# The last row group in one piece: 512 columns a matmul and transfers of 1 MB and 512 KB, in place of two halves with ever smaller transfers

## The chip, the cores and the metric

One Trainium2 chip, one core. The metric is the device time in microseconds (us) of one execution. The profile comes from one more execution of the same program, taken by the hardware profiler.

## What is computed

A small network is run over 1024 rows with two 5128-wide inputs per row, which hold zeros and ones in float32. The wide product with `W_ft` is nearly all of the work; the three layers behind it are tiny.

```python
INPUTS = 5128; L1, L2, L3 = (128, 32, 32)
w = w_in @ W_ft + b_ft                 # (1024, 5128) @ (5128, 128)
b = b_in @ W_ft + b_ft
l0 = us * concatenate([w, b], axis=1) + them * concatenate([b, w], axis=1)
l0 = clip(l0, 0.0, 1.0)
l1 = clip(l0 @ W1 + b1, 0.0, 1.0)      # 256 -> 32
l2 = clip(l1 @ W2 + b2, 0.0, 1.0)      # 32 -> 32
return l2 @ Wo + bo                    # 32 -> 1
```

## The kernel before

**Layout.** The features are the partitions: 5120 of them make 40 tiles of 128, and 8 are left over (they and the bias go through one small matmul, `begin_sums`). The columns are rows of the batch: a group is 256 rows, that is `GC` = 512 columns (both inputs), and there are four groups. A tile of a group is 128 partitions x 512 columns, 256 KB. Sums of one group stand in one PSUM bank of `ft`, 128 x 512.

**The ring.** `x_ring` holds one whole group, 40 tiles or 10 MB, as five slots of 8 tiles (2 MB). SyncE (SP) issues all loads of x. It waits in `slot_free` until the contents of the slot have been converted and checked, and then issues the same slot of the next group.

**Three engines read each piece that lands.** VectorE (DVE) casts it into `x_unit` for TensorE, in units of 1024 columns (`convert`, L378, five buffers). ScalarE (ACT) sums the low 16 bits of every element (`sum_low`, L248): if they are not all zero, a general path at the end does the work again in float32, which these inputs never need. TensorE (PE) multiplies each tile twice, with the high part and with the low part of the weights (`multiply`, L273 and L274).

**The head.** When a group's sums are done, DVE makes `l0` from them in four steps (`mix`: L393, L395, L398, L402). PE and DVE then alternate through three small layers: `layer` 0 (L295), `clip_l1` (L407), `layer` 1 (L299), `clip_l2` (L412), `layer` 2 (L302), `copy_y` (L417). The head of one group is woven into the next group at fixed places: `mix` after the fourth unit, the layers on PE after units 5, 9 and 13, the clips on DVE after units 7, 11 and 15. Both engines run their instructions in the written order, so DVE stands still at a clip until PE has come to that layer.

**The last group** is written out apart. Its 256 rows are treated as two halves of 128 rows (256 columns), which stand one after the other in memory (`x_last`), so it has 80 half tiles of 128 KB. They come in 13 transfers cut at

```python
CUTS = (0, 16, 32, 40, 48, 56, 62, 67, 71, 74, 76, 78, 79, 80)
```

that is, two of 2 MB, three of 1 MB, and then 768 KB down to 128 KB. Each half tile is two matmuls of 256 columns. The first half finishes earlier, and its head is woven into the second half; the second half's head is what is left at the very end, at half the width. Then SP stores `out`.

Of the kernel before, what the change touches and what calls it, by code (L numbers as in the profile page):

```python
# [30 lines left out]
FULL = GROUPS - 1  # L31
HR = GR // 2
HC = GC // 2
# [6 lines left out]
UNITS = TILES // UT  # L40
SLOT_UNITS = T // UT
# [3 lines left out]
STREAMS = FULL + 2  # L45

HT = 2 * T
CUTS = (0, 16, 32, 40, 48, 56, 62, 67, 71, 74, 76, 78, 79, 80)  # L50
# [3 lines left out]
def half_units():  # L54

    out = []
    for k, (a, b) in enumerate(PIECES):
        n = -(-(b - a) // (2 * UT))
        step = -(-(b - a) // n)
        out += [(s, min(s + step, b), k) for s in range(a, b, step)]  # L60
    return out


HALF_UNITS = half_units()
FIRST_HALF = sum(b <= TILES for _, b, _ in HALF_UNITS)

HEAD_AT = ((4, 6, 8), (3, 5, 7))
MIX_AFTER = (3, 1)
CLIP_AFTER = ((6, 8), (4, 6, 8))
CHECKED_FIRST = 6  # L70
CHECKS = CHECKED_FIRST + (FULL - 1) * SLOTS + len(PIECES)

# [10 lines left out]
FIRST = list(zip(FIRST_CUTS, FIRST_CUTS[1:]))  # L83
W_CUTS = (0, 8, 40)
# [3 lines left out]
def build(nc, x_main, x_last, x_rem, w_main, small, biases, sides, out):  # L88
    with ExitStack() as ctx:
# [22 lines left out]
        ones_row = sb("ones_row", [1, GR])  # L112
# [11 lines left out]
        ft = ctx.enter_context(nc.psum_tensor("ft", [P, STREAMS, GC], F32))  # L124
# [47 lines left out]
        def _(sp):  # L172
            def slot_free(r, c):
                sp.wait_ge(converted, UNITS * (r - 1) + SLOT_UNITS * (c + 1))
                sp.wait_ge(checked, CHECKED_FIRST - SLOTS + SLOTS * (r - 1) + c + 1)
# [19 lines left out]
            sp.wait_ge(y_ready, STREAMS)  # L195
# [4 lines left out]
            with sp.If(general != 0):  # L200
                halves = x_last.rearrange("p (h t n) -> p h t n", h=2, n=HC)
# [4 lines left out]
                with sp.Fori(1, FULL) as g:  # L206
# [5 lines left out]
                for c in range(SLOTS):  # L212
                    sp.wait_ge(again_used[c], FULL)
                    for h in range(2):
                        sp.dma_start(x_full[:, c, :, HC * h:HC * h + HC],
                                     halves[:, h, T * c:T * c + T]).then_inc(again_landed[c], 16)
                sp.wait_ge(y_ready, STREAMS + GROUPS)
# [19 lines left out]
        def _(act):  # L237
# [17 lines left out]
            with act.Fori(1, FULL) as r:  # L255
                for c in range(SLOTS):
                    i = SLOTS * (r - 1) + CHECKED_FIRST + c
                    act.wait_ge(x_landed[c], 16 * r)
                    act.wait_ge(checked, i - min(c, 1))
                    sum_low(c % 2, T * GC * c, T * GC * (c + 1), low_sums[:, bass.ds(i, 1)])  # L260
            for k, (a, b) in enumerate(PIECES):
                i = CHECKS - len(PIECES) + k
                act.wait_ge(piece_landed[k], 16)
                act.wait_ge(checked, i - min(k, 1))
                sum_low(k % 2, HC * a, HC * b, low_sums[:, i:i + 1])

        @block.tensor
        def _(pe):
            def multiply(bank, n, buf, w0, tiles, cols, stop):
                x = x_unit[:, buf, 0:tiles * cols].rearrange("p (t n) -> p t n", t=tiles)  # L270
                pe.wait_ge(converted, n + 1)
                for t in range(tiles):
                    nc.tensor.matmul(bank, w_high[:, w0 + t], x[:, t], start=False, stop=False)  # L273
                    mm = nc.tensor.matmul(bank, w_low[:, w0 + t], x[:, t], start=False,  # L274
                                          stop=stop and t == tiles - 1)
                mm.then_inc(unit_used, 1)

            def begin_sums(bank, g, a=0, b=GC):

                rows = slice(32 * g, 32 * g + REM + 1)  # L280
                nc.tensor.matmul(bank, small_sb[rows, WR_AT:WR_AT + L1], xr_sb[rows, a:b], start=True, stop=False)  # L281

            def add_bias(i, n):
                nc.tensor.matmul(head_sums(i, n), head_bias[i], ones_row[:, 0:n // Q], start=True, stop=False)  # L284

            def layer(i, s, n):

                m = n // Q
                sums = head_sums(i, n)
                if i == 0:  # L290
                    pe.wait_ge(l0_ready, s + 1)
                    for q in range(Q):
                        for side in range(2):
                            x = l0[:, side, 0:n].rearrange("p (h q r) -> p h q r", q=Q, r=HR // Q)[:, :, q]
                            mm = nc.tensor.matmul(sums[L2 * q:L2 * q + L2], w1[side], x, start=False, stop=side == 1)  # L295
                    mm.then_inc(h1_done, 1)
                if i == 1:
                    pe.wait_ge(l1_ready, s + 1)
                    nc.tensor.matmul(sums, w2_sb[:, :], l1[:, 0:m], start=False, stop=True).then_inc(h2_done, 1)  # L299
                if i == 2:  # L300
                    pe.wait_ge(l2_ready, s + 1)
                    nc.tensor.matmul(sums, wo_sb[:, :], l2[:, 0:m], start=False, stop=True).then_inc(hy_done, 1)  # L302
# [3 lines left out]
            for g in range(FULL):  # L306
                begin_sums(ft[:, g], g)
            for h in range(2):
                begin_sums(half_bank(h), FULL, HC * h, HC * h + HC)
            for u in range(UNITS):  # L310
                if u % (WT // UT) == 0:
                    pe.wait_ge(w_split, 2 * (u // (WT // UT)) + 2)
                multiply(ft[:, 0], u, u % BUFFERS, UT * u, UT, GC, u == UNITS - 1)
# [3 lines left out]
            with pe.Fori(1, FULL) as r:  # L317
                for u in range(UNITS):
# [12 lines left out]
            last = STREAMS - 1  # L331
            pe.wait_ge(y_ready, last)
            for i in range(3):
                add_bias(i, HR)
            layer(0, last, HR)
            pe.wait_ge(low_maxed, 1)
            nc.tensor.matmul(low_total, low_max[:, :], ones_col[:, :], start=True, stop=True).then_inc(low_totalled, 1)
            layer(1, last, HR)
            layer(2, last, HR)

            pe.wait_ge(redo_known, 1)
            with pe.If(pe.value_load(redo[:, :], min_val=0, max_val=1) != 0):
                for g in range(GROUPS):
                    begin_sums(ft[:, g], g)
                with pe.Fori(0, GROUPS) as g:
# [6 lines left out]
                    for i in range(3):  # L352
                        add_bias(i, GR)
                        layer(i, g + STREAMS, GR)

        @block.vector
        def _(dve):
# [22 lines left out]
            def mix(i, s, bank, row, n):  # L380

                halves = n // HR

                def rows(ap):
                    return ap.rearrange("p (h s r) -> p h s r", h=halves, s=2)

                def side(k):
                    one = ut[:, k, bass.ds(row, n)].rearrange("p (h s r) -> p h s r", h=halves, s=1)
                    return one.to_broadcast([P, halves, 2, HR])

                us, them = rows(by_us[:, 0:2 * n]), rows(by_them[:, 0:2 * n])
                if i == 0:
                    nc.vector.tensor_tensor(us, rows(bank), side(0), ALU.mult).then_inc(mix_step, 1)  # L393
                if i == 1:
                    nc.vector.tensor_tensor(them, rows(bank), side(1), ALU.mult).then_inc(mix_step, 1)  # L395
                if i == 2:
                    dve.wait_ge(mix_step, 3 * s + 2)
                    nc.vector.tensor_tensor(rows(mixed[:, 0:2 * n]), us, them[:, :, ::-1], ALU.add).then_inc(mix_step, 1)  # L398
                if i == 3:
                    dve.wait_ge(mix_step, 3 * s + 3)  # L400
                    to = l0[:, :, 0:n].rearrange("p s (h r) -> p h s r", h=halves)
                    nc.vector.tensor_scalar(to, rows(mixed[:, 0:2 * n]), 0.0, 1.0, ALU.max,  # L402
# [125 lines left out]
```

## Time and profile before

| what | us |
|---|---|
| median of 3 runs (123.24 to 123.77) | 123.57 |
| the profiled execution's own time | 123.22 |
| its span, first to last instruction | 121.4 |
| what lies around the span | 1.8 |

The mean TensorE clock granted over the span is 0.99 of full speed. Engines do not block each other unless a semaphore says so, and an engine's idle time costs nothing by itself: what counts is which wait ends last. In the rows further down a line such as L273 is a line of the kernel before; `<-` behind a bracket names what ended an idle stretch.

### The profile page before, as it was taken

The numbers are of one execution on the slowest core, as the hardware profiler recorded it, in microseconds if no ns is written. First come the engines' busy times: TensorE is split into PE (matmuls) and PEld (weight loads), VectorE is DVE, ScalarE is ACT, GpSimd is POOL, SyncE is SP. The second block draws the span as 40 slices with busy tenths as digits, with TensorE's granted clock in tenths as the row PEclk, the third lists the DMA queues.
The fourth block names the chain that finished last, engine by engine and source line by source line (L and its number), as shares of the span: only waits on it lengthen the run. The fifth ranks groups of instructions, "written<-read, shape, count | busy, mean of one in ns | idle before, by whom it ended". The sixth has DMA issues, their size and how long they took to land.

```text
span 121.4 us, 1596 instructions
## 1 busy us (share of the span) xinstructions
PE 94.7 (78%) x542; PEld 71.6 (59%) x542; DVE 77.4 (64%) x154; ACT 77.2 (64%) x59; POOL 4.7 (4%) x15
## 2 busy tenths in 40 slices
PE   0005991888886987999996979999879799899951
PEld 0003760555544865676574756766759598888940
DVE  2444082999999987457265983572759756835551
ACT  0432062966967749687695796976967899995000
POOL 1410600000000000000000000000000000000000
PEclk9999999999999999999999999999999999999996
DMA  3999999999999999999999999999999999970000
GB/s 81 424 407 402 453 432 432 432 432 421 426 432 410 426 407 432 432 432 426 432 421 432 432 432 432 426 432 426 426 432 402 421 423 407 399 249 1 0 0 9
DMA packets 4691, 44.85 MB, mean 369 GB/s; under 512 B 550, under 2 KB 939, under 8 KB 1867
## 3 DMA queue, kind: packets, MB, share of 16 engines
q1 hardware_dynamic: 4472, 44.57, 87.5%
q10 hardware_dynamic: 212, 0.19, 0.7%
q8 instruction: 4, 0.07, 0.2%
q14 instruction: 3, 0.02, 0.1%
HBM read 44.75 MB, written 0.00 MB: 369 GB/s over the span
## 4 chain that ended last, share of the span: by engine, by line
DMA 66%; PE 16%; DVE 7%; issue 7%; SPq 2%; ACT 0%; ACTq 0%; DVEq 0%
DMA x_ring<-x_main 49%; DMA x_ring<-x_last 17%; PE ft L273 7%; PE ft L274 6%; DVE x_unit L378 3%; PE bc L284 1%; PE bc L299 1%; SPq L181 1%; PE bc L295 1%; DVE mixed L398 1%; DVE by_us L393 1%; SPq L180 1%; DVE by_them L395 1%; DVE w_low L372 0%; PE bc L302 0%
## 5 line engine op out<-in xcount | busy, mean ns | idle before, releaser
L248 ACT ACTIVATE low_copy<-x_ring 128x4096 uint8<-128x4096 uint16 (+7 forms) x29 | 74.1, 2555 | 29.8 <-DMA x_ring<-x_main 27.3
L273 PE MATMUL ft<-x_unit,w_high 128*128 128x512 f32 (+1 forms) x200 | 71.2, 371 | 12.6 <-DVE x_unit L378 12.4
L274 PE MATMUL ft<-x_unit,w_low 128*128 128x512 f32 (+1 forms) x200 | 67.5, 352 | 0.0
L378 DVE CAST x_unit<-x_ring 128x1024 fp32r<-128x1024 f32 (+3 forms) x84 | 51.0, 662 | 21.0 <-DMA x_ring<-x_main 18.7
L273 PEld LDWEIGHTS ft<-x_unit,w_high 128*128 128x128 f32 x200 | 38.4, 192 | 26.8 <-DVE x_unit L378 9.2
L274 PEld LDWEIGHTS ft<-x_unit,w_low 128*128 128x128 f32 x200 | 38.5, 193 | 4.2
L281 PE MATMUL ft<-xr_sb,small_sb 9*128 9x512 f32 (+1 forms) x10 | 2.1, 947 | 10.3 <-DMA xr_sb<-x_rem 10.3
L281 PEld LDWEIGHTS ft<-xr_sb,small_sb 9*128 9x128 f32 x10 | 1.2, 311 | 10.5 <-issue 10.3
L372 DVE TENSOR_TENSOR w_low<-w_sb,w_cut 128x512 fp32r<-128x512 f32 x10 | 6.8, 685 | 0.0
L368 DVE TENSOR_SCALAR w_cut<-w_sb 128x512 uint32<-128x512 uint32 x10 | 4.2, 421 | 3.0 <-DMA w_sb<-w_main 3.0
L248 ACT ACTIVATION_READ_ACCUMULATOR low_copy<-x_ring 128x1 f32 (+1 forms) x29 | 5.4, 187 | 0.0
L284 PE MATMUL bc<-ones_row,bias_sb 1*128 1x64 f32 (+3 forms) x30 | 5.2, 260 | 0.0
L284 PEld LDWEIGHTS bc<-ones_row,bias_sb 1*128 1x128 f32 (+1 forms) x30 | 3.3, 148 | 3.1 <-issue 2.1
L407 DVE TENSOR_SCALAR l<-bc 128x64 f32<-128x64 f32 (+1 forms) x5 | 1.1, 212 | 5.6 <-PE bc L295 5.6
L371 DVE CAST w_high<-w_cut 128x512 fp32r<-128x512 f32 x10 | 4.3, 429 | 0.3
L412 DVE TENSOR_SCALAR l<-bc 128x64 f32<-128x64 f32 (+1 forms) x5 | 1.1, 212 | 5.3 <-PE bc L299 5.3
L393 DVE TENSOR_TENSOR by_us<-ft,ut 128x512 f32 (+2 forms) x5 | 2.9, 580 | 1.9 <-PE ft L274 1.9
L248 ACT ACT_TABLE_LOAD x1 | 1.3, 1283 | 3.8 <-issue 3.8
L417 DVE COPY y_sb<-bc 4x64 f32 (+2 forms) x5 | 1.0, 200 | 3.6 <-PE bc L302 3.6
L398 DVE TENSOR_TENSOR mixed<-by_us,by_them 128x512 f32<-128x512 f32 (+1 forms) x5 | 2.9, 586 | 0.2
L395 DVE TENSOR_TENSOR by_them<-ft,ut 128x512 f32 (+2 forms) x5 | 2.9, 575 | 0.0
L295 PE MATMUL bc<-l,small_sb 128*32 128x64 f32 (+1 forms) x80 | 2.1, 216 | 0.9 <-DVE l L402 0.9
(22 smaller groups left out, 15.2 us busy)
## 6 DMA issues: line engine op xcount, KB each, us to landing
x_ring<-x_main SPq DMA_DIRECT2D x14, 2048.0 KB, 20.7
x_ring<-x_last SPq DMA_DIRECT2D x2, 2048.0 KB, 20.5
x_ring<-x_last SPq DMA_DIRECT2D x3, 1024.0 KB, 18.5
x_ring<-x_main SPq DMA_DIRECT2D x2, 1024.0 KB, 10.0
w_sb<-w_main SPq DMA_DIRECT2D x1, 2048.0 KB, 11.5
x_ring<-x_last SPq DMA_DIRECT2D x1, 768.0 KB, 20.0
x_ring<-x_last SPq DMA_DIRECT2D x1, 640.0 KB, 17.1
w_sb<-w_main SPq DMA_DIRECT2D x1, 512.0 KB, 3.9
```

Source lines behind the costliest of these rows:

```text
L248: nc.scalar.activation(low_copy[:, buf, 0:b - a], low, ACT.Copy, accum_out=place).then_inc(checked, 1)
L273: nc.tensor.matmul(bank, w_high[:, w0 + t], x[:, t], start=False, stop=False)
L274: mm = nc.tensor.matmul(bank, w_low[:, w0 + t], x[:, t], start=False, stop=stop and t == tiles - 1)
L284: nc.tensor.matmul(head_sums(i, n), head_bias[i], ones_row[:, 0:n // Q], start=True, stop=False)
L295: mm = nc.tensor.matmul(sums[L2 * q:L2 * q + L2], w1[side], x, start=False, stop=side == 1)
L368: nc.vector.tensor_scalar(w_cut[:, i % 2].bitcast(U32), w.bitcast(U32), HIGH_BITS, None, ALU.bitwise_and).then_inc(w_masked, 1)
L371: nc.vector.tensor_copy(high, w_cut[:, i % 2]).then_inc(w_split, 1)
L372: nc.vector.tensor_tensor(low, w, w_cut[:, i % 2], ALU.subtract).then_inc(w_split, 1)
L378: nc.vector.tensor_copy(x_unit[:, buf, 0:b - a], x_ring[:, a:b]).then_inc(converted, 1)
L393: nc.vector.tensor_tensor(us, rows(bank), side(0), ALU.mult).then_inc(mix_step, 1)
L395: nc.vector.tensor_tensor(them, rows(bank), side(1), ALU.mult).then_inc(mix_step, 1)
L398: nc.vector.tensor_tensor(rows(mixed[:, 0:2 * n]), us, them[:, :, ::-1], ALU.add).then_inc(mix_step, 1)
```

## The change

The special treatment of the last group goes away. `x_last`, the halves and their PSUM banks are dropped; the last group has the same memory layout as the others, its PE part is one more turn of the loop, and its DVE part is written out with the same units of 1024 columns (two tiles of 512). Only its transfers are cut finer: eight of 4 tiles (1 MB) and four of 2 tiles (512 KB). In addition the last 2 MB slot of the two groups in the middle is loaded and checked as two transfers of 1 MB (`PARTS`). Group 0 keeps its cuts. The remaining head at the end is that of the whole group, 512 columns wide.

```diff
-FULL = GROUPS - 1
+LAST = GROUPS - 1
-HC = GC // 2
-CUTS = (0, 16, 32, 40, 48, 56, 62, 67, 71, 74, 76, 78, 79, 80)
+CUTS = (0, 4, 8, 12, 16, 20, 24, 28, 32, 34, 36, 38, 40)
 PIECES = list(zip(CUTS, CUTS[1:]))
-HEAD_AT = ((4, 6, 8), (3, 5, 7))
-MIX_AFTER = (3, 1)
-CLIP_AFTER = ((6, 8), (4, 6, 8))
+UNIT_TILES = [(a, a + UT) for a in range(0, TILES, UT)]
+HEAD_AT = (5, 9, 13)
+CLIP_AFTER = (7, 11, 15)
+PART_CUTS = (0, 8, 16, 24, 32, 36, 40)
+PARTS = list(zip(PART_CUTS, PART_CUTS[1:]))
...
@@ SP
-            for r in range(1, FULL):
-                for c in range(SLOTS):
-                    slot_free(r, c)
-                    sp.dma_start(x_full[:, c], x_main[r, :, T * c:T * c + T]).then_inc(x_landed[c], 16)
-            held = -1
+            for r in range(1, LAST):
+                for c, (a, b) in enumerate(PARTS):
+                    tiles_free(r, b)
+                    sp.dma_start(x_ring[:, GC * a:GC * b],
+                                 x_main[r, :, a:b].rearrange("p t n -> p (t n)")).then_inc(x_landed[c], 16)
             for k, (a, b) in enumerate(PIECES):
-                if (b - 1) // HT > held:
-                    held = (b - 1) // HT
-                    slot_free(FULL, held)
-                sp.dma_start(x_ring[:, HC * a:HC * b],
-                             x_last[:, HC * a:HC * b]).then_inc(piece_landed[k], 16)
+                tiles_free(LAST, b)
+                sp.dma_start(x_ring[:, GC * a:GC * b],
+                             x_main[LAST, :, a:b].rearrange("p t n -> p (t n)")).then_inc(piece_landed[k], 16)
...
@@ PE
-            with pe.Fori(1, FULL) as r:
-                for u in range(UNITS):
-                    multiply(ft[:, r], UNITS * r + u, u % BUFFERS, UT * u, UT, GC, u == UNITS - 1)
-                    if u in (5, 9, 13):
-                        add_bias((u - 5) // 4, GR)
-                        layer((u - 5) // 4, r - 1, GR)
-
-            for j, (a, b, _) in enumerate(HALF_UNITS):
-                h = a // TILES
-                multiply(half_bank(h), UNITS * FULL + j, j % BUFFERS, a - h * TILES, b - a, HC, b % TILES == 0)
-                if j - h * FIRST_HALF in HEAD_AT[h]:
-                    i = HEAD_AT[h].index(j - h * FIRST_HALF)
-                    add_bias(i, (GR, HR)[h])
-                    layer(i, FULL - 1 + h, (GR, HR)[h])
+            with pe.Fori(1, GROUPS) as r:
+                for u in range(len(UNIT_TILES)):
+                    multiply(ft[:, r], len(UNIT_TILES) * r + u, u % BUFFERS, u)
+                    if u in HEAD_AT:
+                        add_bias(HEAD_AT.index(u))
+                        layer(HEAD_AT.index(u), r - 1)
...
@@ DVE, last group
+            for u, (a, b) in enumerate(UNIT_TILES):
+                for k, (begin, end) in enumerate(PIECES):
+                    if begin < b and a < end:
+                        dve.wait_ge(piece_landed[k], 16)
+                convert(len(UNIT_TILES) * LAST + u, u % BUFFERS, GC * a, GC * b)
+                of_group_before(LAST - 1, u)
+            dve.wait_ge(unit_used, len(UNIT_TILES) * GROUPS)
+            for i in range(4):
+                mix(i, LAST, LAST)
```

On SP's queue the loads of x behind group 0 stand so before (sizes are partitions x elements; 128x4096 is 2 MB):

```order
L186 DMA x_ring<-x_main 128x4096 x10
L192 DMA x_ring<-x_last 128x4096 x2
L192 DMA x_ring<-x_last 128x2048 x3
L192 DMA x_ring<-x_last 128x1536
L192 DMA x_ring<-x_last 128x1280
L192 DMA x_ring<-x_last 128x1024
L192 DMA x_ring<-x_last 128x768
L192 DMA x_ring<-x_last 128x512 x2
L192 DMA x_ring<-x_last 128x256 x2
```

And so now, where L170 is the loop over `PARTS` and L174 that over `PIECES`:

```order
L170 DMA x_ring<-x_main 128x4096 x4
L170 DMA x_ring<-x_main 128x2048 x2
L170 DMA x_ring<-x_main 128x4096 x4
L170 DMA x_ring<-x_main 128x2048 x2
L174 DMA x_ring<-x_main 128x2048 x8
L174 DMA x_ring<-x_main 128x1024 x4
```

The same bytes come in 24 transfers in place of 23, none of them under 512 KB.

On DVE the second part of the last group stands so before, from the end of the first half (its `mix`) on:

```order
L393 TENSOR_TENSOR by_us<-ft,ut 128x256
L395 TENSOR_TENSOR by_them<-ft,ut 128x256
L398 TENSOR_TENSOR mixed<-by_us,by_them 128x256
L402 TENSOR_SCALAR l<-mixed 128x2x128
L378 CAST x_unit<-x_ring 128x1024 x2
L378 CAST x_unit<-x_ring 128x768
L407 TENSOR_SCALAR l<-bc 128x32
L378 CAST x_unit<-x_ring 128x768 x2
L412 TENSOR_SCALAR l<-bc 128x32
```

In its place stands now, from the clip of the second layer of the group before to the end's `mix`:

```order
L372 TENSOR_SCALAR l<-bc 128x64
L342 CAST x_unit<-x_ring 128x1024 x4
L376 COPY y_sb<-bc 4x64
L342 CAST x_unit<-x_ring 128x1024 x4
L355 TENSOR_TENSOR by_us<-ft,ut 128x512
L357 TENSOR_TENSOR by_them<-ft,ut 128x512
L360 TENSOR_TENSOR mixed<-by_us,by_them 128x512
L364 TENSOR_SCALAR l<-mixed 128x2x2x128
```

The head in the middle of the group is gone, and the one `mix` at the end works on 512 columns. On PE the head at the end has moved from behind written-out code to directly behind the loop's branch:

```order
L251 MATMUL ft<-x_unit,w_low 128x512
L290 REGISTER_ALU
L290 COMPARE_AND_BRANCH
L260 MATMUL bc<-ones_row,bias_sb 128x64 x2
L260 MATMUL bc<-ones_row,bias_sb 4x64
L270 MATMUL bc<-l,small_sb 32x64 x8
```

Here L251 is the last matmul of the last unit and L260 the biases of the final head, whose matmuls are 64 columns wide where they were 32.

## Rows read from the trace of the kernel before

**Rows 1.** The page: span, slices of the DMA, share of the chain that ended last

```profile
span 121.4 us, 1596 instructions
DMA  3999999999999999999999999999999999970000
DMA 66%; PE 16%; DVE 7%; issue 7%; SPq 2%; ACT 0%; ACTq 0%; DVEq 0%
```

**Rows 2.** Stretches: length, busy PE PEld DVE ACT POOL, PEclk, DMA share, GB/s

```profile
70.00:94.40 24.40, 22.21 (x122) 16.64 (x122) 15.42 (x28) 18.56 (x10) 0.00 (x0) 1.00 1.01 427
98.00:102.00 4.00, 4.00 (x33) 3.60 (x31) 2.09 (x5) 3.92 (x6) 0.00 (x0) 1.00 0.98 408
104.00:107.00 3.00, 2.68 (x22) 2.48 (x21) 2.66 (x6) 3.00 (x7) 0.00 (x0) 1.00 1.02 396
```

**Rows 3.** SP's queue over time: start, length, of the third and the last transfer

```profile
78.72 0.33 SPq L192 DMA_DIRECT2D x_ring<-x_last  x1
94.48 2.39 SPq L192 DMA_DIRECT2D x_ring<-x_last  x1
```

**Rows 4.** DMA issues: KB, us from issue to landing, of those two

```profile
x_ring<-x_last SPq DMA_DIRECT2D x1, 1024.0 KB, 18.4
x_ring<-x_last SPq DMA_DIRECT2D x1, 128.0 KB, 15.3
```

**Rows 5.** DVE over time, start of the last group: start, length, idle before

```profile
84.73 2.50 DVE L378 CAST x_unit<-x_ring 128x1024 fp32r<-128x1024 f32 x4 [1.26 <-DMA x_ring<-x_main]
89.53 2.50 DVE L378 CAST x_unit<-x_ring 128x1024 fp32r<-128x1024 f32 x4 [2.31 <-DMA x_ring<-x_last]
91.95 0.68 DVE L393 TENSOR_TENSOR by_us<-ft,ut 128x512 f32<-128x512 f32 x1
...
94.43 1.90 DVE L378 CAST x_unit<-x_ring 128x1024 fp32r<-128x1024 f32 x3
97.23 0.23 DVE L407 TENSOR_SCALAR l<-bc 128x64 f32<-128x64 f32 x1 [0.91 <-PE bc L295]
```

**Rows 6.** ACT over time: checks of 2 MB, 1 MB and 512 KB

```profile
94.42 3.62 ACT L248 ACTIVATE low_copy<-x_ring 128x4096 uint8<-128x4096 uint16 x1 [1.18 <-DMA x_ring<-x_last]
...
102.16 1.91 ACT L248 ACTIVATE low_copy<-x_ring 128x2048 uint8<-128x2048 uint16 x1 [0.23 <-DMA x_ring<-x_last]
...
106.90 1.06 ACT L248 ACTIVATE low_copy<-x_ring 128x1024 uint8<-128x1024 uint16 x1
```

**Rows 7.** PE over time, three places in and ahead of the last group

```profile
85.48 0.50 PE L273 MATMUL ft<-x_unit,w_high 128*128 128x512 f32 x1 [0.34 <-DVE x_unit L378]
85.81 0.39 PE L274 MATMUL ft<-x_unit,w_low 128*128 128x512 f32 x1
86.05 0.39 PE L273 MATMUL ft<-x_unit,w_high 128*128 128x512 f32 x1
...
96.11 0.28 PE L274 MATMUL ft<-x_unit,w_low 128*128 128x256 f32 x1
...
96.68 0.45 PE L295 MATMUL bc<-l,small_sb 128*32 128x64 f32 x16
97.06 0.38 PE L273 MATMUL ft<-x_unit,w_high 128*128 128x256 f32 x1
...
115.64 0.28 PE L274 MATMUL ft<-x_unit,w_low 128*128 128x256 f32 x1
```

**Rows 8.** Waits of PE from 94.5 to 116 us: total, times, longest

```profile
PE ft L273 <- DVE x_unit L378: 1.1, 2, 0.8
```

**Rows 9.** All engines over time, the end of the program

```profile
115.96 0.42 DVE L393 TENSOR_TENSOR by_us<-ft,ut 128x256 f32<-128x256 f32 x1 [1.57 <-PE ft L274]
...
117.56 0.34 PE L295 MATMUL bc<-l,small_sb 128*32 128x32 f32 x15 [0.93 <-DVE l L402]
...
119.21 0.18 DVE L417 COPY y_sb<-bc 4x32 f32<-4x32 f32 x1 [0.31 <-PE bc L302]
119.41 0.34 SPq L196 DMA_DIRECT2D out<-y_sb  x1
```

More of the change, by code:

```diff
@@ L83, with build @@
 FIRST = list(zip(FIRST_CUTS, FIRST_CUTS[1:]))
+PART_CUTS = (0, 8, 16, 24, 32, 36, 40)
+PARTS = list(zip(PART_CUTS, PART_CUTS[1:]))
+CHECKS = len(FIRST) + (LAST - 1) * len(PARTS) + len(PIECES)
 W_CUTS = (0, 8, 40)
 W_FIRST = list(zip(W_CUTS, W_CUTS[1:]))
-def build(nc, x_main, x_last, x_rem, w_main, small, biases, sides, out):
+def build(nc, x_main, x_rem, w_main, small, biases, sides, out):
     with ExitStack() as ctx:
@@ L172, in _, with tiles_free @@
         def _(sp):
[L173 to L175 removed]
+            def tiles_free(r, end):
+                sp.wait_ge(converted, len(UNIT_TILES) * (r - 1) + sum(a < end for a, _ in UNIT_TILES))
+                if r == 1:
+                    sp.wait_ge(checked, sum(a < end for a, _ in FIRST))
+                else:
+                    sp.wait_ge(checked, len(FIRST) + len(PARTS) * (r - 2) + sum(a < end for a, _ in PARTS))
             for k, (a, b) in enumerate(FIRST):
@@ L211, in _ @@
                                          x_main[g, :, T * c + a:T * c + a + T // 2]).then_inc(again_landed[c], 16)
[L212 to L217, printed above, removed]
+                sp.wait_ge(y_ready, 2 * GROUPS)
                 sp.dma_start(out, y_sb[:, :]).then_inc(out_stored, 16)
@@ L254, in _ @@
                 sum_low(k % 2, GC * a, GC * b, low_sums[:, k:k + 1])
-            with act.Fori(1, FULL) as r:
-                for c in range(SLOTS):
-                    i = SLOTS * (r - 1) + CHECKED_FIRST + c
+            with act.Fori(1, LAST) as r:
+                for c, (a, b) in enumerate(PARTS):
+                    i = len(PARTS) * (r - 1) + len(FIRST) + c
                     act.wait_ge(x_landed[c], 16 * r)
-                    act.wait_ge(checked, i - min(c, 1))
-                    sum_low(c % 2, T * GC * c, T * GC * (c + 1), low_sums[:, bass.ds(i, 1)])
+                    act.wait_ge(checked, i - 1)
+                    sum_low(c % 2, GC * a, GC * b, low_sums[:, bass.ds(i, 1)])
             for k, (a, b) in enumerate(PIECES):
@@ L263, in _, with multiply, begin_sums, add_bias @@
                 act.wait_ge(piece_landed[k], 16)
-                act.wait_ge(checked, i - min(k, 1))
-                sum_low(k % 2, HC * a, HC * b, low_sums[:, i:i + 1])
+                act.wait_ge(checked, i - 1)
+                sum_low(k % 2, GC * a, GC * b, low_sums[:, i:i + 1])
         @block.tensor
         def _(pe):
-            def multiply(bank, n, buf, w0, tiles, cols, stop):
-                x = x_unit[:, buf, 0:tiles * cols].rearrange("p (t n) -> p t n", t=tiles)
+            def multiply(bank, n, buf, u):
                 pe.wait_ge(converted, n + 1)
[L272 to L275, printed above, removed]
+                for t, w in enumerate(range(*UNIT_TILES[u])):
+                    x = x_unit[:, buf, GC * t:GC * t + GC]
+                    nc.tensor.matmul(bank, w_high[:, w], x, start=False, stop=False)
+                    mm = nc.tensor.matmul(bank, w_low[:, w], x, start=False, stop=w == TILES - 1)
                 mm.then_inc(unit_used, 1)
-            def begin_sums(bank, g, a=0, b=GC):
+            def begin_sums(bank, g):
                 rows = slice(32 * g, 32 * g + REM + 1)
[L281 to L289, printed above, removed]
+                nc.tensor.matmul(bank, small_sb[rows, WR_AT:WR_AT + L1], xr_sb[rows, :], start=True, stop=False)
+            def add_bias(i):
+                nc.tensor.matmul(head_sums(i), head_bias[i], ones_row[:, :], start=True, stop=False)
+            def layer(i, s):
+                sums = head_sums(i)
                 if i == 0:
@@ L378, in convert, with mix @@
                 nc.vector.tensor_copy(x_unit[:, buf, 0:b - a], x_ring[:, a:b]).then_inc(converted, 1)
-            def mix(i, s, bank, row, n):
-                halves = n // HR
+            def mix(i, m, g):
                 def rows(ap):
-                    return ap.rearrange("p (h s r) -> p h s r", h=halves, s=2)
+                    return ap.rearrange("p (h s r) -> p h s r", h=2, s=2)
                 def side(k):
-                    one = ut[:, k, bass.ds(row, n)].rearrange("p (h s r) -> p h s r", h=halves, s=1)
-                    return one.to_broadcast([P, halves, 2, HR])
-                us, them = rows(by_us[:, 0:2 * n]), rows(by_them[:, 0:2 * n])
+                    one = ut[:, k, bass.ds(g * GR, GR)].rearrange("p (h s r) -> p h s r", h=2, s=1)
+                    return one.to_broadcast([P, 2, 2, HR])
+                us, them, sums = rows(by_us[:, :]), rows(by_them[:, :]), rows(ft[:, g])
@@ L392, in mix @@
                 if i == 0:
-                    nc.vector.tensor_tensor(us, rows(bank), side(0), ALU.mult).then_inc(mix_step, 1)
+                    nc.vector.tensor_tensor(us, sums, side(0), ALU.mult).then_inc(mix_step, 1)
                 if i == 1:
-                    nc.vector.tensor_tensor(them, rows(bank), side(1), ALU.mult).then_inc(mix_step, 1)
+                    nc.vector.tensor_tensor(them, sums, side(1), ALU.mult).then_inc(mix_step, 1)
                 if i == 2:
-                    dve.wait_ge(mix_step, 3 * s + 2)
@@ L462, in _, with of_group_before @@
-            s, row = STREAMS - 1, ROWS - HR
-            dve.wait_ge(unit_used, UNITS * FULL + len(HALF_UNITS))
-            for m in range(4):
-                mix(m, s, half_bank(1), row, HR)
+                nc.vector.tensor_copy(y_sb[:, bass.ds(g * (GR // Q), GR // Q)], head_sums(2)).then_inc(y_ready, 1)
+            def of_group_before(g, u):
+                if u == 3:
+                    dve.wait_ge(unit_used, len(UNIT_TILES) * (g + 1))
+                    for i in range(4):
+                        mix(i, g, g)
+                if u == CLIP_AFTER[0]:
+                    clip_l1(g)
+                if u == CLIP_AFTER[1]:
+                    clip_l2(g)
+                if u == CLIP_AFTER[2]:
+                    copy_y(g, g)
@@ L466, in _ @@
+            for u, (a, b) in enumerate(UNIT_TILES):
+                for k, (begin, end) in enumerate(PIECES):
[4 more added lines that the diff above has]
+            dve.wait_ge(unit_used, len(UNIT_TILES) * GROUPS)
+            for i in range(4):
+                mix(i, LAST, LAST)
             dve.wait_ge(checked, CHECKS)
```

161 lines of the change are left out of this document (53 added, 108 removed).

## The prediction

> **What bounds the kernel now.** I read the page first, then stretches of the trace, then each engine over time around the last group. The slices of the page show the DMA full from the second to the 35th of 40 slices, and two thirds of the chain that ended last is DMA [rows 1]. So for some 109 us the time is bytes over rate, and 427 GB/s is what the trace holds in a stretch of 2 MB transfers [rows 2]. The change leaves the bytes as they are; it can act on that part only through the rate.
>
> The rest is what happens behind the last byte. The last transfer is issued at 94.48 and takes 15.3 us, so it lands at 109.8 [rows 3, 4]. But PE's last matmul starts at 115.64 and ends at 115.92 [rows 7]. PE is 6.1 us behind the data. Why? The second 2 MB of the last group lands at 94.42, where ACT's wait for it ends [rows 6], and DVE starts on it [rows 5]. From 94.5 to 116 PE waits 1.1 us in all [rows 8]: it is the bound there, with 64 of 80 half tiles and six small layers ahead of it. The reader is to see that the small transfers at the end (128 KB) buy nothing, since PE is nowhere near them when they land. What put PE behind is the 2 MB landings at 89.5 and 94.4, for which it sat idle. Behind PE's last matmul come mix, three layers and the store: 5.4 us from 115.96 to 121.4 [rows 1, 9].
>
> **The change, part by part. When does the last byte land?** 2 MB transfers come every 4.90 us (94.43 - 89.53, and 2.097 MB at 427 GB/s is 4.91) [rows 2, 5]. For 1 MB: ACT waits for the fifth piece until 102.16 [rows 6]; three 1 MB pieces thus come between 94.43 and 102.16, 2.58 us each. The stretch from 98 to 102 says 408 GB/s, 2.57 [rows 2]. The first of the three alone took 78.72 + 18.4 - 94.43 = 2.69 [rows 3, 4, 5]. I take 2.57, with 2.45, half of a 2 MB transfer, and 2.70 as bounds. For 512 KB the stretch 104 to 107, of 768 to 512 KB transfers, has 396 GB/s: 0.524 MB in 1.32 [rows 2]; I take 1.33.
>
> Count from 84.73, where group 2 is complete [rows 5]. Two split slots in the middle groups cost 2 x (2 x 2.57 - 4.90) = 0.48. The last group takes 8 x 2.57 + 4 x 1.33 = 25.9. The last landing is then 84.73 + 0.48 + 25.9 = 111.1, 1.3 us later than before. That is the price of the change. By the bounds it is 84.73 + 5 x 4.90 = 109.2, or with 2.70 and 1.35: 84.73 + 1.0 + 21.6 + 5.4 = 112.7.
>
> The Trainium skill (DMA: Bandwidth & Descriptors, the section on fast HWDGE) gives 2 KiB per partition as what saturates the DMAs of this generation. Both new sizes (8 and 4 KiB per partition) are above it; by that rule the last landing would be at 109.2, and the trace, with 408 GB/s at 8 KiB beside 427 at 16, does not agree. The case without any loss of rate is the first rival below, on rows alone.
>
> **Can PE keep up?** A matmul of 512 columns follows the one before after 0.23 to 0.24 us (86.05 - 85.81) [rows 7]. A unit is four, 0.92; two units (1 MB) are 1.84 against 2.57 of DMA. The first unit behind an idle stretch starts 0.75 after its cast (85.48 - 84.73) [rows 5, 7]. A small layer costs PE 0.83: from 96.11 to 97.06 are 0.95, less 0.12 for the matmul itself [rows 7]. Its clip on DVE waits for PE, as at 97.23 [rows 5], and the casts behind it wait too; the next units of PE then stand already converted, since the layer comes two units ahead of the clip. The tightest place is mix of group 2: units 2 and 3 land at 85.2 + 5.1 = 90.3, their casts take 1.3 (half of the 2.50 for four), mix 2.48 (94.43 - 91.95) [rows 5], so unit 4 is cast from 94.1 and PE starts it at 94.85. If PE then never waited, 16 units and three layers would be done 16 x 0.92 + 3 x 0.83 = 17.2 later, and 0.16 for the end of the last one: 112.2. The DMA allows: landing 111.1, + 0.75 to the first matmul of the last unit, + 0.33 + 0.235 + 0.235 + 0.39 for its four (85.48 to 85.81 the first step, 0.39 the last) [rows 7] = 113.05. The DMA is later, so it decides. Against 115.92 before, the sums are ready 2.87 us earlier. **This is the gain.**
>
> ACT keeps up as well: 1.91 for 1 MB and 1.06 for 512 KB [rows 6], under 2.57 and 1.33, and the last check ends about 112.3, before mix does (115.5). SP issues in the order in which slots come free, 18.4 us ahead of the landing [rows 3, 4], so that an issue which comes some tenths later is hidden by that queue; it would cost what it is late only if the queue ran dry.
>
> **The tail is wider.** Mix on 256 columns goes from 115.96 to PE's start at 117.56 less 0.05, 1.55; on 512 it is 2.48 [rows 5, 9]: + 0.93. The first layer's matmuls take 0.45 in place of 0.34 [rows 7, 9], + 0.11. A DVE instruction of this head is 0.23 with 64 columns [rows 5] and 0.18 with 32 [rows 9]: two clips and the copy at + 0.04 each, and layers 1 and 2 by the same measure at + 0.03 each, are estimates from these: 0.29 in all. The biases of this head run on PE beside mix. The store and what follows it stay (119.41 to 121.4) [rows 1, 9].
>
> **Sum:** - 2.87 + 0.93 + 0.29 = - 1.65. The profiled execution took 123.22, which gives 121.6; its own time is 0.35 below the median of the runs, 123.57, which gives **121.9**.
>
> **Rivals.**
> *Full rate (0.17).* 1 MB transfers lose nothing in a queue that holds only such sizes; the stretch 98 to 102 also has the neighbours of other sizes around it. Then the last landing is at 109.2, and PE decides: units 2 and 3 land at 89.6, PE starts unit 4 at 89.6 + 1.3 + 2.48 + 0.75 = 94.15, and ends 17.4 later, at 111.5. That is 4.4 earlier, less 1.22: 3.2 us, about 120.4. For it speaks that the queue is full at every size (share 0.98 to 1.02) [rows 2]; against it that the rate falls all the same.
> *Smaller transfers eat the gain (0.12).* Every 1 MB costs what the first did, 2.69. Landing 112.7, PE ends 114.65, 1.3 earlier, and the wider tail takes 1.2: nothing is left, 123.5. Against it: the next two took 2.5 each.
> *Slower (0.08).* The same term further on: twelve transfers in a row, each with its own completion, at over 2.70 us a MB. From there the kernel is slower, by fourteen times what a MB costs more (four in the split slots, ten in the last group); at 2.8 that is + 1.4, 124.9. No row shows such a price for 1 MB, and the tail of pieces down to 128 KB still averaged (109.8 - 94.43) / 6 = 2.56 a MB [rows 3, 4, 5].
> *The head's code behind PE's loop comes late (0.03).* Mix covers 2.48 us of it, and PE's step out of the loop before was hidden under an idle stretch of a microsecond.
> The forecast itself has 0.60; its own range is 121.1 to 122.8.
>
> **How the numbers follow.** A difference of under 0.5% (0.6 us) can't be told from none here. Full rate and the forecast lie beyond it on the fast side, with a little of the third case: faster 0.80; third case, mostly, 0.12 the same; slower 0.08. The range takes in the full rate's 120.4 and ends where the third case begins: 120.2 to 122.9.
>
> **What would show it.** Right: the last cast of the last group starts near 111, behind a wait for the DMA; PE waits for casts throughout the last group, several tenths at each piece; the last 512-column matmul ends near 113; mix ends near 115.5; 400 to 410 GB/s from 90 to 110; a span near 119.8. The first rival is right if the last cast starts by 109.5 and PE stands at it without a wait. The forecast is wrong if DVE and PE, locked together by mix and the clips, fall behind the landings, or if a hole opens in the DMA's share.

## The result and the profile after

The changed kernel takes 120.88 us (median of 4 runs, 120.79 to 120.98), the kernel before 123.67 (4 runs): ratio 0.9782, 95% interval 0.9766 to 0.9798, that is 2.7 us or 2.2% faster. The forecast was 121.9, faster by 1.65.

The page of the changed kernel, the rows that answer to [rows 1]:

```profile
span 118.9 us, 1403 instructions
DMA  3999999999999999999999999999999999994000
DMA 65%; PE 16%; issue 9%; DVE 5%; SPq 1%; ACT 1%; ACTq 0%; DVEq 0%
```

The DMA is full to the 36th slice, and then, unlike before, little is left. The same stretches as in [rows 2] (length, busy time of PE, PEld, DVE, ACT and POOL, granted clock, DMA share, GB/s):

```profile
70.00:94.40 24.40, 22.26 (x109) 15.95 (x108) 16.52 (x31) 20.55 (x15) 0.00 (x0) 1.00 1.01 422
98.00:102.00 4.00, 4.00 (x20) 3.07 (x19) 2.21 (x4) 3.51 (x4) 0.00 (x0) 1.00 1.01 420
104.00:107.00 3.00, 3.00 (x16) 2.08 (x15) 1.91 (x4) 2.49 (x4) 0.00 (x0) 1.00 1.01 404
```

From 98 to 102 all transfers are of 1 MB, as in the kernel before, and the rate is 420, not 408. DVE of the changed kernel over time through the last group, for [rows 5] (L342 is the cast, L355 the first step of mix, L376 the copy of y):

```profile
87.70 1.30 DVE L342 CAST x_unit<-x_ring 128x1024 fp32r<-128x1024 f32 x2 [1.11 <-DMA x_ring<-x_main]
90.19 1.29 DVE L342 CAST x_unit<-x_ring 128x1024 fp32r<-128x1024 f32 x2 [1.19 <-DMA x_ring<-x_main]
91.41 0.68 DVE L355 TENSOR_TENSOR by_us<-ft,ut 128x512 f32<-128x512 f32 x1
...
93.79 2.66 DVE L342 CAST x_unit<-x_ring 128x1024 fp32r<-128x1024 f32 x4
...
105.09 1.30 DVE L342 CAST x_unit<-x_ring 128x1024 fp32r<-128x1024 f32 x2 [1.22 <-DMA x_ring<-x_main]
...
110.13 0.69 DVE L342 CAST x_unit<-x_ring 128x1024 fp32r<-128x1024 f32 x1 [0.51 <-DMA x_ring<-x_main]
112.11 0.69 DVE L355 TENSOR_TENSOR by_us<-ft,ut 128x512 f32<-128x512 f32 x1 [1.29 <-PE ft L251]
...
116.64 0.21 DVE L376 COPY y_sb<-bc 4x64 f32<-4x64 f32 x1 [0.47 <-PE bc L277]
```

A cast whose idle time a DMA ended marks a landing. Seven transfers of 1 MB land between 87.70 and 105.09: 2.48 us each. Four of 512 KB follow to 110.13: 1.26 each. The last landing is at 110.1 (before: 109.8), where 111.1 was forecast. PE in the same kernel, the starts of unit 4 and of the last unit, its last matmul, and the first layer of the final head:

```profile
94.53 0.50 PE L250 MATMUL ft<-x_unit,w_high 128*128 128x512 f32 x1 [1.48 <-DVE x_unit L342]
...
110.47 0.39 PE L251 MATMUL ft<-x_unit,w_low 128*128 128x512 f32 x1
110.88 0.50 PE L250 MATMUL ft<-x_unit,w_high 128*128 128x512 f32 x1
...
111.69 0.39 PE L251 MATMUL ft<-x_unit,w_low 128*128 128x512 f32 x1
...
114.64 0.45 PE L270 MATMUL bc<-l,small_sb 128*32 128x64 f32 x16 [1.79 <-DVE l L364]
```

And its waits from 85 to 112.1 us (in total, times, longest):

```profile
PE ft L250 <- DVE x_unit L342: 1.5, 1, 1.5
```

PE waits once, for mix (the next unit's cast stands behind mix on DVE). From 94.53 on it works almost without a pause, and the last unit still starts when its cast allows: 110.88 is 0.75 behind the last landing, and only 0.18 behind the end of the step of the matmul before it (110.47 + 0.23). The two limits of the prediction, landing and PE's own work, nearly meet. From the last landing to the sums are 1.95 us, as forecast. The sums are ready at 112.08 against 115.92 before, 3.84 earlier; from there to the end of the last copy the changed kernel takes 116.85 - 112.11 = 4.74 against 3.43 before ([rows 9], 119.39 - 115.96), 1.31 more. The sum is - 2.5, and the span went from 121.4 to 118.9.

### The profile page after: what moved, and what is told of

It reads as the page before. It is cut to its first block, busy times and chain, and to the rows that moved or that the text cites. A ratio compares the mean times of both kernels' runs of the same rounds, so it can differ in the third digit from the quotient of the medians.

```text
span 118.9 us, 1403 instructions
## 1 busy us (share of the span) xinstructions
PE 91.5 (77%) x434; PEld 64.8 (54%) x434; DVE 76.5 (64%) x143; ACT 77.5 (65%) x61; POOL 5.3 (4%) x15
## 4 chain that ended last, share of the span: by engine, by line
DMA 65%; PE 16%; issue 9%; DVE 5%; SPq 1%; ACT 1%; ACTq 0%; DVEq 0%
DMA x_ring<-x_main 65%; PE ft L250 7%; PE ft L251 6%; DVE x_unit L342 1%; DVE mixed L360 1%; DVE by_us L355 1%; DVE by_them L357 1%; PE bc L260 1%; PE bc L270 1%; SPq L164 1%; PE bc L274 1%; ACT low_copy L224 1%; PE bc L277 0%; DVE l L364 0%; SPq L165 0%
## 5 line engine op out<-in xcount | busy, mean ns | idle before, releaser
L224 ACT ACTIVATE low_copy<-x_ring 128x2048 uint8<-128x2048 uint16 (+2 forms) x30 | 74.3, 2477 | 30.0 <-DMA x_ring<-x_main 30.0
L250 PE MATMUL ft<-x_unit,w_high 128*128 128x512 f32 x160 | 66.8, 417 | 12.5 <-DVE x_unit L342 12.4
L342 DVE CAST x_unit<-x_ring 128x1024 fp32r<-128x1024 f32 x80 | 51.2, 688 | 24.5 <-DMA x_ring<-x_main 24.3
L251 PE MATMUL ft<-x_unit,w_low 128*128 128x512 f32 x160 | 63.6, 398 | 0.0
L250 PEld LDWEIGHTS ft<-x_unit,w_high 128*128 128x128 f32 x160 | 30.7, 192 | 28.5 <-issue 7.9
L251 PEld LDWEIGHTS ft<-x_unit,w_low 128*128 128x128 f32 x160 | 30.8, 192 | 5.6
L260 PEld LDWEIGHTS bc<-ones_row,bias_sb 1*128 1x128 f32 (+1 forms) x24 | 2.6, 148 | 3.6 <-issue 3.5
L260 PE MATMUL bc<-ones_row,bias_sb 1*128 1x64 f32 (+1 forms) x24 | 4.2, 265 | 0.0
L355 DVE TENSOR_TENSOR by_us<-ft,ut 128x512 f32 (+1 forms) x4 | 2.7, 685 | 1.3 <-PE ft L251 1.3
L210 POOL PARTITION_BROADCAST ut<-sides_sb x1 | 2.9, 2858 | 3.1 <-DMA sides_sb<-sides 3.1
L360 DVE TENSOR_TENSOR mixed<-by_us,by_them 128x512 f32<-128x512 f32 x4 | 2.8, 693 | 0.1
```

What stands on the lines that cost most here:

```text
L224: nc.scalar.activation(low_copy[:, buf, 0:b - a], low, ACT.Copy, accum_out=place).then_inc(checked, 1)
L250: nc.tensor.matmul(bank, w_high[:, w], x, start=False, stop=False)
L251: mm = nc.tensor.matmul(bank, w_low[:, w], x, start=False, stop=w == TILES - 1)
L260: nc.tensor.matmul(head_sums(i), head_bias[i], ones_row[:, :], start=True, stop=False)
L342: nc.vector.tensor_copy(x_unit[:, buf, 0:b - a], x_ring[:, a:b]).then_inc(converted, 1)
L355: nc.vector.tensor_tensor(us, sums, side(0), ALU.mult).then_inc(mix_step, 1)
```

## The experiments

Two things were to be settled: where the 3.84 us came from, since PE hardly waited in either kernel, and why the landings came sooner than forecast. Each ratio is to the kernel before, run beside it on the same chip; the figures in brackets are the lowest and highest run, and for a ratio its 95% interval.

**Cuts alone, halves kept** (on the kernel before):

```diff
-CUTS = (0, 16, 32, 40, 48, 56, 62, 67, 71, 74, 76, 78, 79, 80)
+CUTS = (0, 8, 16, 24, 32, 40, 48, 56, 64, 68, 72, 76, 80)
```

> The kernel before with its two halves, but the last group's transfers cut as in the changed kernel (eight of 1 MB, four of 512 KB; middle groups unsplit). Theory A, size of the landings: PE was behind because of the 2 MB landings, so the cuts alone bring nearly all of the gain; PE's last matmul ends near 113 and the time is 120.5 or less, since the tail stays narrow. Theory B, PE's own work: behind unit 4 PE hardly waits in either kernel, and the halves cost it a second set of small layers (about 1.8 us), slower columns (0.7) and a mix in the middle (0.5); then only the earlier start of unit 4 (94.2 in place of 95.2) is gained, PE ends near 114.9, and the time is about 122.6.

Measured: 122.27 us (5 runs, 121.98 to 122.74), ratio 0.9887 (0.9859 to 0.9915). Its unit 4 on PE and its final mix on DVE:

```profile
94.01 0.39 PE L273 MATMUL ft<-x_unit,w_high 128*128 128x256 f32 x1 [0.71 <-DVE x_unit L378]
```

```profile
114.72 0.42 DVE L393 TENSOR_TENSOR by_us<-ft,ut 128x256 f32<-128x256 f32 x1 [1.33 <-PE ft L274]
```

From unit 4 to the sums PE takes 20.7 us (94.01 to 114.68), as in the kernel before (95.18, 0.75 behind the cast at 94.43 of [rows 5], to 115.92 of [rows 7]). Theory B holds: the cuts only move its start, here by 1.17.

**Halves away, 2 MB transfers kept** (on the changed kernel):

```diff
-CUTS = (0, 4, 8, 12, 16, 20, 24, 28, 32, 34, 36, 38, 40)
+CUTS = (0, 8, 16, 24, 32, 34, 36, 38, 40)
```

> The changed kernel, with the last group's first 8 MB in four transfers of 2 MB in place of eight of 1 MB (four of 512 KB at the end stay). Theory A (size of landings): back to near 123.0, the halves being worth little. Theory B (PE's own work): units 4 and on land at 95.0, PE starts them at 95.75 in place of 94.53 and is the bound from there: end 113.3, time 122.1.

Measured: 122.35 us (122.12 to 123.41), ratio 0.9903 (0.9869 to 0.9937). PE and DVE there:

```profile
95.58 0.50 PE L250 MATMUL ft<-x_unit,w_high 128*128 128x512 f32 x1 [0.79 <-DVE x_unit L342]
```

```profile
113.58 0.69 DVE L355 TENSOR_TENSOR by_us<-ft,ut 128x512 f32<-128x512 f32 x1 [3.05 <-PE ft L251]
```

PE starts unit 4 a microsecond later than in the changed kernel and takes 18.0 us from there (17.55 in the changed kernel), not 20.7. On one chip, where the kernel before had 123.74, the cuts alone bring 1.5 us, and the undivided group without the 1 MB cuts 1.4 (it keeps the split slots and the 512 KB end). Both together bring 2.7, by the ratio 0.9782 of the changed kernel, which had no run on this chip. The parts add up within 0.2. The 1.4 is what is left after the wider tail has taken its 1.3.

**Sizes like those of before, halves away** (on the changed kernel):

```diff
-CUTS = (0, 4, 8, 12, 16, 20, 24, 28, 32, 34, 36, 38, 40)
+CUTS = (0, 8, 16, 20, 24, 28, 31, 34, 36, 37, 38, 39, 40)
```

> The changed kernel, with the last group's transfers in sizes like those of the kernel before: 2, 2, 1, 1, 1 MB, 768, 768, 512 KB and four of 256 KB. On the price of 1 MB: in the kernel before three in a row took 2.58 us each, in the changed kernel eight in a row 2.49. Theory D: small transfers queued behind slow the 1 MB ones, so they take 2.57 here. Theory E: a 1 MB transfer costs the same 2.49 in both, and the first behind a 2 MB one lands late by what the slowest of the 16 DMA engines is behind; then the first comes some 0.2 late and the others at 2.49. On the time: PE starts units 4 and on at 95.8 as with 2 MB transfers, so 122.2, whatever the small ones at the end do.

Measured: 121.76 us (121.26 to 121.92), ratio 0.9861 (0.9842 to 0.9880), 0.4 under the forecast. From issue and time to landing, the 1 MB transfers take 2.52, 2.42 and 2.47 (the time to landing is given in tenths). Theory D is out, and the 0.2 of theory E for the first of them is not there either. PE starts unit 4 at 95.48 and takes 17.2 us to the sums, without a wait; with the 2 MB transfers it took 18.0, since it waited for one of them again. This, and a start 0.3 earlier than forecast, is where the 0.4 comes from. The last landing is at 109.8, and PE, which was behind, ends 2.9 us later, at 112.7: as in the kernel before, the small transfers at the end meet an engine that is not there yet.

**The kernel before, once more:**

> The kernel before once more, for a second trace of its landings: the fifth transfer of the last group lands 7.73 us behind the second again if that is a property of the order of sizes, and 7.45 behind it (2.49 each) if the first trace was a chance one.

Measured: 123.45 us. SP's queue over time and the DMA issues, for the third and the fifth transfer of its last group:

```profile
78.95 0.33 SPq L192 DMA_DIRECT2D x_ring<-x_last  x1
83.86 0.33 SPq L192 DMA_DIRECT2D x_ring<-x_last  x1
```

```profile
x_ring<-x_last SPq DMA_DIRECT2D x1, 1024.0 KB, 18.2
```

Both took 18.2. The third landed at 97.15, the fifth at 102.06, and ACT's wait for the second had ended at 94.67: 7.4 for three, not 7.73. The late landing behind the first 1 MB transfer, on which the forecast's price rested, was chance of one trace; the stretch from 98 to 102 has 414 GB/s this time, not 408.

**Middle groups unsplit** (on the changed kernel):

```diff
-PART_CUTS = (0, 8, 16, 24, 32, 36, 40)
+PART_CUTS = (0, 8, 16, 24, 32, 40)
...
-                    act.wait_ge(checked, i - 1)
+                    act.wait_ge(checked, i - min(c, 1))
```

A group then has five checks on ACT, which use two buffers in turn; the changed wait, here and in the last group, keeps the first check of a group from using the buffer of the one before too early.

> The changed kernel, with the last 2 MB of the two middle groups in one transfer again. If the split costs 0.24 us each in the rate and buys nothing, every landing of the last group comes 0.5 earlier (the last at 109.65), PE starts unit 4 at 94.05 and ends at 111.6, and the time is 120.4. Rival: the split is needed, because PE would come late out of group 2 (it ends there at 89.4); then 120.9 or more.

Measured: 120.90 us (120.40 to 121.12), ratio 0.9764 (0.9736 to 0.9791): no difference that these runs tell. Its last cast starts at 109.68 and its final mix at 111.66, 0.45 earlier than in the changed kernel's trace, as expected (whether the missing split did this is taken up below). But the end does not follow. Its layers on PE, and its stretches:

```profile
114.19 0.68 PE L270 MATMUL bc<-l,small_sb 128*32 128x64 f32 x16 [1.79 <-DVE l L364]
...
115.24 0.69 PE L274 MATMUL bc<-l,w_sb 128*128 128x64 f32 x2 [0.37 <-DVE l L368]
```

```profile
112.50:113.50 1.00, 0.00 (x0) 0.00 (x0) 0.96 (x2) 0.00 (x0) 0.00 (x0) 1.00 0.00 0
114.00:115.00 1.00, 0.68 (x18) 0.56 (x18) 0.27 (x3) 0.00 (x0) 0.00 (x0) 0.50 0.00 0
```

The clock column reads 1.00 while PE stands idle beside mix, and 0.50 (1.2 GHz in place of 2.4) when its layers come. They take 0.68 and 0.69 where the changed kernel's profile has 0.45 and 0.43 at a clock of 1.00. From mix to the last copy this run needs 5.20 us in place of 4.74: the 0.45 of the earlier landings is gone.

**Mix spread over four casts** (on the changed kernel):

```diff
-                if u == 3:
+                if u == 1:
                     dve.wait_ge(unit_used, len(UNIT_TILES) * (g + 1))
-                    for i in range(4):
-                        mix(i, g, g)
+                if 1 <= u <= 4:
+                    mix(u - 1, g, g)
```

> The changed kernel, with the four steps of mix of the group before placed one each behind casts 1 to 4, in place of all four behind cast 3. PE's wait of 1.5 us at unit 4 should fall to 0.5 and unit 5 end at 95.5 in place of 96.4. If the last landing (110.1) decides the end, the time stays at 120.9 and PE waits for the last casts instead; if PE's own backlog still decides, it falls by 0.2 to 0.9, to 120.0 to 120.7.

Measured: 120.76 us (120.59 to 120.94), ratio 0.9756 (0.9732 to 0.9779). PE's waits from 88 us to the sums fall from 1.5 to 0.3. The last cast and the final mix on DVE:

```profile
109.86 0.69 DVE L342 CAST x_unit<-x_ring 128x1024 fp32r<-128x1024 f32 x1 [0.53 <-DMA x_ring<-x_main]
111.85 0.69 DVE L355 TENSOR_TENSOR by_us<-ft,ut 128x512 f32<-128x512 f32 x1 [1.29 <-PE ft L251]
```

Mix starts 1.99 behind the landing, as in the changed kernel (1.98). So with PE's backlog smaller the last landing still sets the sums, and the clock fell again here (first layer 0.68).

**Idle matmuls beside mix, to hold the clock** (on the changed kernel). The results go to a bank that nobody reads:

```diff
+        spare = ctx.enter_context(nc.psum_tensor("spare", [P, 512], F32))
...
             for i in range(3):
                 add_bias(i)
+            for _ in range(6):
+                nc.tensor.matmul(spare[:, :], w_high[:, 0], x_unit[:, 0, 0:GC], start=True, stop=True)
             layer(0, LAST)
```

First the changed kernel once more, without them, for its own spread:

> The changed kernel as it is, beside the others on one chip, to have its own spread: 120.9, within 0.2. If the granted clock at the end varies from run to run, the runs with the lower mean clock are the longer ones, by up to 0.5.

Measured: 120.89 us (120.45 to 121.04), ratio 0.9778 (0.9755 to 0.9801). The two runs with a mean clock of 0.99 took 120.45 and 120.48, the three with 0.953 to 0.972 took 120.89 to 121.04, as expected. The mean is that of the whole execution, though, and in this run's trace the clock is low for a while in the middle as well, so it does not show where the time went.

Then with the six matmuls:

> The changed kernel, with six matmuls whose results nobody reads (512 columns, into a spare bank) behind the biases of the last head, where PE stands idle for 1.8 us beside mix. Theory C: PE's idle time beside the wider mix lets its granted clock fall before the last three layers in some runs, which costs up to 0.46 us; then the clock stays at 1.00 to the end in every run and the time is 120.5 to 120.7. Rival: the clock is no part of it, and the time stays at 120.9.

Measured: 120.88 us (120.61 to 121.13), ratio 0.9793 (0.9773 to 0.9813). PE in this kernel:

```profile
112.90 1.66 PE L301 MATMUL spare<-x_unit,w_high 128*128 128x512 f32 x6
114.75 0.46 PE L271 MATMUL bc<-l,small_sb 128*32 128x64 f32 x16 [0.20 <-DVE l L367]
```

In the profiled run the mean granted clock is 1.000, and the layers are at full speed; three of the other four runs had 0.979 to 0.986, so theory C's "in every run" is not shown. The median is that of the changed kernel, so the rival has it here. In both profiled runs of the changed kernel the first layer still ran at full speed (0.45 and 0.46) and the clock fell only behind it. From mix to the last copy the run with idle matmuls takes 4.64 us (112.22 to 116.86), those two 4.74 and 4.83: there was only 0.1 to 0.2 to be won in them.

Both edits at once, unsplit middle groups and idle matmuls:

> The kernel with unsplit middle groups, and the same six idle matmuls. In its first run the sums were ready 0.45 us earlier and the end was not, because the last layers ran at half clock. Theory C: with the clock kept up the 0.45 is seen, and the time is 120.2 to 120.4. Rival: something else takes the 0.45 back (120.9).

Measured: 120.57 us (120.20 to 120.86), ratio 0.9754 (0.9734 to 0.9773), beside 0.9793 of the kernel above on the same chip: 0.3 us, of the 0.5 to 0.7 expected, and the two intervals touch. In the profiled run the landings themselves were late (the last at 110.29). Group 2 lands complete between 84.6 and 85.3 in the seven traces without a split and between 84.9 and 85.3 in the seven with it, so the price of a split slot, 0.24 in the forecast, is smaller than what a single trace can tell, and the 0.45 of the unsplit kernel's first trace isn't shown to come from the split.

**All together, with a finer end.** Spread mix, unsplit middle groups, idle matmuls, and:

```diff
-CUTS = (0, 4, 8, 12, 16, 20, 24, 28, 32, 34, 36, 38, 40)
+CUTS = (0, 4, 8, 12, 16, 20, 24, 28, 32, 34, 36, 38, 39, 40)
-UNIT_TILES = [(a, a + UT) for a in range(0, TILES, UT)]
+UNIT_TILES = [(a, a + UT) for a in range(0, 30, UT)] + [(a, a + 1) for a in range(30, TILES)]
```

> All together: mix of the group before spread over casts 1 to 4, unsplit middle groups, the last ten tiles of each group cast one by one, the last 512 KB in two transfers of 256 KB, and the six idle matmuls. If the last landing (109.65) decides the end, the last cast takes 0.41 in place of 0.69 and two matmuls are left behind it in place of four: sums ready at 109.65 + 0.46 + 0.33 + 0.39 = 110.8, against 112.1 in the changed kernel; time 119.4 to 119.6. Rival: the last landing moves later by the extra transfer, or PE's backlog decides: 120.2.

Measured: 120.03 us (119.94 to 120.35), ratio 0.9730 (0.9712 to 0.9748), against 0.9778 of the changed kernel beside it. It is 0.9 us faster than the changed kernel, with four edits at once; what each of them brings is not told apart by this run. The sums are ready at 111.4, not 110.8; its waits of PE from 75 to 112 us:

```profile
PE ft L251 <- DVE x_unit L345: 0.4, 2, 0.2
```

PE now works for 36 us almost without a pause. Of the missing 0.6, one half is the last landing, at 109.96 and not 109.65, and the other is the rival, PE's backlog: the sums come 1.43 behind that landing, where 1.18 was expected.

The same kernel with `PART_CUTS` as in the changed one:

> The combined kernel with the last 2 MB of the middle groups split again, as in the changed kernel. In the combined kernel PE waited only 0.4 us from 75 to 112, so PE's backlog from the end of group 2 decided (sums ready 111.4, 0.3 behind what the last landing allowed). With the split, half of that slot comes 2.4 us earlier: the landing decides again, sums ready at 110.0 + 1.2 = 111.2, time 119.8 to 120.0. Rival: the split costs 0.2 us each in the landings and gives nothing: 120.2 or more.

Measured: 120.23 us (120.11 to 120.28), ratio 0.9720 (0.9704 to 0.9736) with another set of runs of the kernel before. PE's waits were 0.5, and mix started at 111.59, no earlier (last landing 110.12). The split is not seen to help.

And the combined kernel without its idle matmuls:

> The combined kernel without the six idle matmuls. If the clock at the end falls in most runs, 0.2 to 0.4 us longer than with them (120.03): 120.2 to 120.4, with a mean clock under 0.98. Rival: the clock is worth nothing here, 120.0.

Measured: 120.09 us, ratio 0.9713 (0.9688 to 0.9737). The six runs were 119.83, 119.92, 119.94, 120.24, 120.65 and 120.70; the profiled one of 120.65 had a clock of 0.50 in the layers and 5.2 us from mix to the last copy. With the idle matmuls the five runs lay between 119.94 and 120.35, on another chip. That looks as if they take off the long runs, but it isn't shown: the medians are the same, and on the changed kernel they took none off (120.61 to 121.13 with them, 120.45 to 121.04 without).

## Why the prediction was right, and where it was off

**That DMA bounds most of the time, and PE was 6.1 us behind the last landing:** right, in a second trace of the kernel before too (landing 109.80, sums at 116.15).

**The last landing at 111.1:** the step that was mis-sized, and most of the error. It was 110.1. The terms were "I take 2.57" for 1 MB, measured 2.48, and 1.33 for 512 KB, measured 1.26; together 10 MB in 24.9 us, not 25.9. The rows had a warning: behind the late first transfer the next two took 2.52 each ((102.16 - 97.12) / 2), as the rival with 2.69 says itself. The smaller sizes do cost something, but far less: by the landings of the 14 traces the 10 MB of the last group took 24.7 us with the first 8 MB in transfers of 2 MB and 24.9 to 25.0 in the eleven traces with 1 MB transfers in place of some or all of them, and the kernel before, with its sizes from 2 MB to 128 KB, 24.9 once and 25.2 once. The 0.48 for the split slots fitted (group 2 was complete at 85.2) by luck: at 2.48 a MB they cost 2 x (2 x 2.48 - 4.90) = 0.12, and the rest is the spread from trace to trace. The Trainium skill (DMA: Bandwidth & Descriptors, the section on fast HWDGE) with its 2 KiB per partition was nearer than my reading: 420 GB/s at 8 KiB beside 427 at 16, not 408. It would have given a landing 0.9 too early.

**From the landing to the sums, 0.75 + 1.20:** right to 0.01.

**Where the gain is from:** only half right. I wrote that 2 MB landings had put PE behind. They account for the start of unit 4, 95.18 against 94.53 (94.01 with the cuts alone, where group 2 was complete at 84.7 and not 85.2). The larger part is PE's own work behind it: 20.7 us with halves, 17.6 without. The trace of before had that. PE in it, around the mix in the middle and around each layer of the first half:

```profile
105.11 0.28 PE L274 MATMUL ft<-x_unit,w_low 128*128 128x256 f32 x1
105.72 0.39 PE L273 MATMUL ft<-x_unit,w_high 128*128 128x256 f32 x1 [0.32 <-DVE x_unit L378]
...
107.61 0.28 PE L274 MATMUL ft<-x_unit,w_low 128*128 128x256 f32 x1
...
108.44 0.39 PE L273 MATMUL ft<-x_unit,w_high 128*128 128x256 f32 x1
...
110.02 0.28 PE L274 MATMUL ft<-x_unit,w_low 128*128 128x256 f32 x1
...
110.81 0.36 PE L273 MATMUL ft<-x_unit,w_high 128*128 128x256 f32 x1
...
112.04 0.29 PE L274 MATMUL ft<-x_unit,w_low 128*128 128x256 f32 x1
...
112.56 0.39 PE L273 MATMUL ft<-x_unit,w_high 128*128 128x256 f32 x1
```

That is a second set of small layers (1.8 us: steps of 0.83, 0.79 and 0.52, less 0.12 each) and the mix in the middle, during which PE ran dry (0.5: 0.61 less 0.12). Further there are 128 matmuls at 0.119 to 0.12 against 64 at 0.228 (0.7). Together these are 3.0 of the 3.2; the rest was not traced. My sum was right without this, because it took PE's old end from the trace and worked out the new one by the landing.

**PE's floor of 112.2, and "the DMA is later, so it decides":** the floor was a little high. PE started unit 4 at 94.53, not 94.85, and 17.2 us of work, as measured without a wait in the kernel with the sizes of before, would end at 111.7. With the landing 1.0 earlier than forecast the two limits nearly fell together (sums at 112.08), and the landing decided by some 0.3. That PE would wait "several tenths at each piece" was wrong: it waited once, 1.5 us for mix. The spread mix shows that the landing holds the end even without that backlog.

**The wider tail, + 1.22:** measured + 1.31. With the clock at full speed to the last copy, in the trace with idle matmuls, it was 4.64, that is + 1.21: the parts were right. What the forecast left out is that PE stands idle for 1.8 us beside the wider mix (0.93 before), and that the clock may fall behind that. It cost 0.1 and 0.2 in the changed kernel's two traces, and nearly 0.6 in three of its variants (5.20 and 5.21 in place of 4.64).

**The full-rate rival** came nearer than the forecast: 120.4 against 120.88 measured, and 121.9 forecast. Its landing at 109.2 did not come (110.1), and PE alone did not decide, so it too is right only in part. I gave it 0.17 for want of a second trace. The slower rivals have nothing for them, and neither has late code: PE's first layer of the last head waited for mix alone, and started 2.53 us behind mix's start (112.11 to 114.64), the 2.48 + 0.05 of the sum.

## What to carry to other kernels

When an engine hardly waits behind the point from which it is late, count its instructions from there to the end in both versions, before blaming what made it late: here the start was worth 0.65 us and the work 3.2, of which the wider tail took 1.3 back. Dividing the last stage to shorten the tail did not pay here, because the engine that had the division's extra work to do never caught up with the data. And a price read off three transfers in one trace is no price: a second trace of the same kernel moved it from 2.58 to under 2.5 us a MB, most of the disputed term.

## What the runs showed of the hardware

Loads of 2 MB, 1 MB and 512 KB in a full queue (16, 8 and 4 KB per partition) cost 2.45, 2.48 and 2.52 us a MB. The forecast had 2.45, 2.57 and 2.66. The time at which group 2 is complete differs by up to 0.7 us from trace to trace (84.6 to 85.3), more than such a term.

After PE had stood idle for 1.8 us beside mix, its granted clock went from 1.00 to 0.50, and not at the same place each time: behind the second layer and within it in the two traces of the changed kernel (second layer 0.43 and 0.53 us), ahead of the first in three variants (0.68). With 0.93 us of idle time, in both traces of the kernel before, the three layers ran at full speed (0.34, 0.41 and 0.22 us in both). In the four traces with six idle matmuls there it was 1.00 to the last copy, and in the fourth it fell a microsecond behind it. The Trainium skill (TensorE: Matmul & The Clock Gate, What's actually happening) says that the throttled state is the default and activity releases it, and that at a kernel's start the moment of the change varies from run to run; these traces agree on the first, and show the same variation at the end.
